# Attention block: the wait for the side bank's readers moved behind the values, and every maximum taken one place later

**Profile.** One profiled execution on the slowest core, in us unless ns is written; L12 is line 12 of the kernel. 1 busy time (PEld: TensorE's weight loads), 2 busy tenths in 40 slices (PEclk: granted clock), 3 DMA queues, 4 the chain that ended last, 5 costly groups with the idle time before them and its releaser, 6 DMA issues.

```text
span 3905.3 us, 66323 instructions
## 1 busy us (share of the span) xinstructions
PE 3519.3 (90%) x23852; PEld 1454.4 (37%) x23852; DVE 2775.3 (71%) x2791; ACT 1987.9 (51%) x2413; POOL 2733.3 (70%) x1407
## 2 busy tenths in 40 slices
PE   2888999999999999999999999999999999999996
PEld 1333333333333333333333333343333343333332
DVE  7677777777777777777777777777777777777772
ACT  1354555555555555555555555555555555554443
POOL 1366777777777777777777777777777777776775
PEclk9899999999999999999999999999999999999998
DMA  2111112112112112112112112112112112111112
GB/s 88 28 34 50 50 50 66 50 50 67 50 50 66 51 50 66 50 50 67 50 50 66 50 51 66 50 50 66 51 50 66 50 50 66 50 50 55 39 52 73
DMA packets 215376, 213.04 MB, mean 55 GB/s; under 512 B 122080, under 2 KB 122336, under 8 KB 215008
## 3 DMA queue, kind: packets, MB, share of 16 engines
q1 hardware_dynamic: 215008, 208.37, 18.8%
HBM read 173.15 MB, written 34.61 MB: 53 GB/s over the span
## 4 chain that ended last, share of the span: by engine, by line
PE 80%; DVE 9%; issue 5%; ACT 3%; POOL 2%; DMA 1%; DVEq 0%; SPq 0%; POOLq 0%
PE pv L490 24%; PE side L411 9%; PE maxes L458 8%; PE side L413 8%; PE side L412 8%; PE score L476 4%; PE score L474 4%; PE score L472 4%; PE side L423 3%; PE side L425 3%; PE side L424 3%; DVE k_lo L830 2%; DVE q_lo L834 2%; DVE neg_max L840 2%; ACT q_hi L607 2%
## 5 line engine op out<-in xcount | busy, mean ns | idle before, releaser
L941 POOL TENSOR_TENSOR key_sums_all<-key_sums_all,prob_all 128x1024 f32<-128x1024 f32 x768 | 1808.6, 2355 | 606.8 <-ACT prob_all L623 565.7
L840 DVE TENSOR_REDUCE neg_max<-maxes 128x2 f32<-128x1024 f32 x1018 | 1248.1, 1226 | 995.1 <-PE maxes L458 969.9
L623 ACT ACTIVATE prob_all<-prob_all,exp_bias 128x1024 f32<-128x1024 f32 x1024 | 1162.8, 1147 | 875.0 <-DVE prob_all L856 871.9
L856 DVE TENSOR_TENSOR prob_all<-score,shift 128x1024 f32<-128x1024 f32 x1024 | 1201.6, 1215 | 14.5 <-DMA shift<-neg_rows 8.7
L490 PE MATMUL pv<-prob_all,v 128*64 128x512 f32 x4096 | 996.2, 607 | 179.5 <-DVE k_lo L830 90.9
L938 POOL TENSOR_TENSOR key_sums_all<-prob_all 128x1024 f32<-128x1024 f32 x128 | 301.2, 2353 | 396.4 <-ACT prob_all L623 396.4
L490 PEld LDWEIGHTS pv<-prob_all,v 128*64 128x64 f32 x4096 | 252.6, 136 | 661.7 <-issue 409.1
L458 PE MATMUL maxes<-k_hi,q_hi 64*128 64x512 f16 x2036 | 415.8, 405 | 90.0 <-ACT q_hi L607 58.4
L472 PE MATMUL score<-q_hi,k_hi 64*128 64x512 f16 x2048 | 392.9, 379 | 4.0 <-DVE prob_all L856 4.0
L476 PE MATMUL score<-q_hi,k_lo 64*128 64x512 f16 x2048 | 393.7, 380 | 0.0
L474 PE MATMUL score<-q_lo,k_hi 64*128 64x512 f16 x2048 | 393.4, 380 | 0.0
(11 more groups left out here) (112 smaller groups left out, 3484.8 us busy)
## 6 DMA issues: line engine op xcount, KB each, us to landing
shift<-neg_rows SPq DMA_DIRECT2D x256, 256.0 KB, 4.2
denom<-inverse_sums SPq DMA_DIRECT2D x256, 128.0 KB, 2.9
x_res<-in_x SPq DMA_DIRECT2D x128, 256.0 KB, 4.5
out_y<-y_tile SPq DMA_DIRECT2D x128, 256.0 KB, 2.0
x_norm<-in_x SPq DMA_DIRECT2D x58, 512.0 KB, 5.1
z_cols<-z_rows SPq DMA_DIRECT2D x256, 2.0 KB, 2.1
prob_all<-in_L_conv_qkv_w SPq DMA_DIRECT2D x3, 1024.0 KB, 12.3
o_hi<-in_x SPq DMA_DIRECT2D x4, 512.0 KB, 5.2
```

Of the source, the lines that this page charges most:

```text
L623: act.activation(prob[u % SLOTS], prob[u % SLOTS], ACT.Exp, bias=exp_bias[:, 0:1], scale=SCALE).then_inc(s_exp, 1)
L840: dve.tensor_reduce(neg_max[qh][:, :, j, kh], bank[:], AX_X, ALU.max, negate=True).then_inc(s_maxed, 1)
L856: dve.tensor_tensor(prob[u % SLOTS], score[u % 2][:], shift[qh][:], ALU.add).then_inc(s_sub, 1)
L941: pool.tensor_tensor(acc, acc, prob[u % SLOTS], ALU.add).then_inc(s_pool, 1)
```

**Starting point.**

- median of three runs: 3905.0 us (3904.32 to 3905.81)
- profiled execution: time, span: 3907.09 us, 3905.3 us
- TensorE busy: 3519.3 us, 90%
- VectorE busy: 2775.3 us, 71%
- GpSimd busy: 2733.3 us, 70%
- ScalarE busy: 1987.9 us, 51%
- granted TensorE clock, mean: 0.991 of full
- chain that ended last: TensorE 80%, VectorE 9%, issue 5%, ScalarE 3%
- `shift` from `neg_rows`, issue to landing: 4.2 us median, 256 KB, 256 times

**Task.**

```python
# x (16, 512, 32, 32), 8 heads of 64, L = 1024, 32 groups
h = group_norm(x, norm_w, norm_b)
qkv = jnp.einsum('oc,bcl->bol', qkv_w, h.reshape(B, C, L)) + qkv_b[None, :, None]
q, k, v = ...                       # (B, 8, L, 64) each
attn = jax.nn.softmax(jnp.einsum('bnqd,bnkd->bnqk', q, k) * scale, axis=-1)
h = jnp.einsum('bnqk,bnkd->bnqd', attn, v)
h = jnp.einsum('oc,bcl->bol', proj_w, h) + proj_b[None, :, None]
return h.reshape(B, C, H, W) + x
```

**Change tried.** In a block without a grouped product the wait for the last reader of `side` stands directly ahead of the side product, behind the values and the second maximum tile. (With a grouped product, in blocks 2 and 4, it stays ahead of the values, since that product writes `side` there.) One maximum tile fewer is taken ahead of the first pair, so every later one stands one place later: the first maximum of the next pair is the second of block 3, and the eighth of a half is the first of blocks 3 and 7, where `neg_both` now follows it. VectorE's order goes with it.

```diff
--- before.py
+++ after.py
@@ -72,7 +72,7 @@
     K0, K1, Q0, Q1, V0, V1, O0, O1 = range(8)
 
     FIRST = ((0, K0), (0, K1), (0, Q0), (0, Q1), (0, V0), (0, V1), (1, K0))
-    MAXES_AHEAD = 10
+    MAXES_AHEAD = 9
 
     x_tiles = x.rearrange("b (t p) h w -> (b t) p (h w)", p=P)
     out_tiles = out.rearrange("b (t p) h w -> (b t) p (h w)", p=P)
@@ -459,6 +459,19 @@
                                    k_hi[par][r, kh * HALF : (kh + 1) * HALF], start=True, stop=True)
                 mm.then_inc(s_max, 1)
 
+            def maximum(t, par, b, e, qkv):
+
+                n = t.at(2 * LT, MAXES_AHEAD + 2 * b + e)
+                step = MAXES_AHEAD - LT + 2 * b + e
+                if step < 8:
+                    max_tile(n, par, 1, step)
+                elif qkv:
+                    if step == 8:
+                        pe.wait_ge(s_qkhi, t.at(4, 4 + 3))
+                    if step == 16:
+                        pe.wait_ge(s_qkhi, t.at(4, 4 + 4))
+                    max_tile(n, 1 - par, step // 8 - 1, step % 8)
+
             def scores(t, par, u):
 
                 qh, kt = divmod(u, LT)
@@ -512,25 +525,11 @@
             def pair(t, par, before, qkv, ahead, norm, proj):
                 for b in range(BLOCKS):
                     u = 2 * b
-                    n = t.at(2 * LT, MAXES_AHEAD + 2 * b)
-                    measured = b < 3 or qkv
-                    step = 2 + 2 * b
-                    if step < 8:
-                        of_max = (par, 1, step)
-                    elif step < 16:
-                        of_max = (1 - par, 0, step - 8)
-                    else:
-                        of_max = (1 - par, 1, step - 16)
-                    if measured:
-                        if b == 3:
-                            pe.wait_ge(s_qkhi, t.at(4, 4 + 3))
-                        if b == 7:
-                            pe.wait_ge(s_qkhi, t.at(4, 4 + 4))
-                        max_tile(n, of_max[0], of_max[1], of_max[2])
+                    maximum(t, par, b, 0, qkv)
                     scores(t, par, u)
                     scores(t, par, u + 1)
                     grouped = norm and b in (2, 4)
-                    if grouped or side_groups(t)[b]:
+                    if grouped:
                         side_read(*side_before(t, b))
                     if grouped and b == 2:
                         group_product(t + AHEAD)
@@ -542,10 +541,11 @@
                     elif before:
                         values(t - 1, 1 - par, 2 * LT - 2)
                         values(t - 1, 1 - par, 2 * LT - 1)
-                    if measured:
-                        max_tile(n + 1, of_max[0], of_max[1], of_max[2] + 1)
+                    maximum(t, par, b, 1, qkv)
                     if side_groups(t)[b]:
                         target, group = side_groups(t)[b]
+                        if not grouped:
+                            side_read(*side_before(t, b))
                         if group in (K1, K0):
                             pe.wait_ge(s_hlo, target.of_image().at(1, CT))
                         if group == O0:
@@ -870,24 +870,24 @@
             for n in range(8, MAXES_AHEAD):
                 reduce_max(n, 1, n - 8, max_banks[n % 3])
 
+            def maximum(t, b, e, qkv):
+
+                step = MAXES_AHEAD - LT + 2 * b + e
+                if step < 8 or qkv:
+                    reduce_max(t.at(2 * LT, MAXES_AHEAD + 2 * b + e), 0 if 8 <= step < 16 else 1, step % 8)
+                if step == 7:
+                    max_columns(t, 1)
+                if step == 15 and qkv:
+                    max_columns(t + 1, 0)
+
             def pair(t, par, before, qkv, ahead, norm, proj):
                 for b in range(BLOCKS):
-                    n = t.at(2 * LT, MAXES_AHEAD + 2 * b)
-                    step = 2 + 2 * b
-                    qh = 0 if 8 <= step < 16 else 1
-                    measured = b < 3 or qkv
-                    if measured:
-                        reduce_max(n, qh, step % 8)
+                    maximum(t, b, 0, qkv)
                     if b > 0 and side_groups(t)[b - 1] and side_groups(t)[b - 1][1] < V0:
                         side_low(*side_groups(t)[b - 1])
                     shifted(t, 2 * b)
                     shifted(t, 2 * b + 1)
-                    if measured:
-                        reduce_max(n + 1, qh, step % 8 + 1)
-                    if b == 2:
-                        max_columns(t, 1)
-                    if b == 6 and qkv:
-                        max_columns(t + 1, 0)
+                    maximum(t, b, 1, qkv)
                     if b == 1 and before:
                         inverses(t - 1)
                     if norm and b == 0:
```

**Forecast.** TensorE was taken to bound the loop. Removing waits of 90.9 + 88.6 + 58.4 = 238 us gave 3667 us; with 20 to 30 us returned, the forecast was 3688 us, range 3660 to 3745.

**After the run.** New time over old: 0.9378, so faster.

The changed kernel takes 3662.56 us (3660.22 to 3666.54, 4 runs) against 3905.4 us beside it: 242.8 us less, ratio 0.9378, 95% interval 0.9367 to 0.9389. The forecast was 3688 us, with a range of 3660 to 3745.

The account below looks back on a forecast made before the run.

Parts of the forecast that it names:

- the wait for q_hi: Once a pair block 3's first maximum waits for ScalarE's q_hi copy; moved behind the values, its 58.4 us should go.
- The four waits for k_lo and q_lo: Four times a pair TensorE waits ahead of the values for VectorE's side bank reads; 90.9 + 88.6 us should vanish.
- The sum of 238 us: TensorE's removed idle time, 90.9 + 88.6 + 58.4 us; 3667 us if nothing comes back.
- The give-back of 20 to 30 us: Later neg_both makes VectorE wait about half to one us twice a pair; 0.3 to 0.5 us a pair returns to TensorE.
- the one maxima bank: VectorE's work in the four low-part blocks fits under one block of TensorE, so this bank stays just ahead.
- The way to the slower side: Broadcasts land over 4 us late each pair behind residual loads, every delay reaching TensorE: about 3925 us; slower given 0.04.

**Why the prediction was right.**

The main cause of the 242.8 us is that TensorE no longer stands still while ScalarE and VectorE read the side bank: with that wait moved alone the kernel was 196.3 us faster. The later maxima, which took away the wait for q_hi, brought the rest. The loop is bound by TensorE alone (busy 96% of the changed kernel's span, 54.10 of 54.10 us in a pair), so each idle stretch taken from it comes off the time.

**The four waits for k_lo and q_lo: right.** These are the waits, four in each pair of heads, until VectorE has read the side bank for the low part of K or Q. They were forecast to vanish because 2.28 us of matmuls (the values and one maximum) now stand in front of waits that cost 0.8 us. They did: with this wait moved and the order of the maxima left alone the kernel took 3710.3 us, 196.3 us less. With the wait only half as far back, behind the values of one key tile, it took 3677.0 us, so what counts is that about 0.9 us of other work covers it. The rest of the distance is worth 14.4 us, because with the wait there the readers end just behind the point where the second tile's values could start: in three of the four blocks of a pair the eight value matmuls took 2.06, 2.09 and 2.17 us instead of 1.94.

**The wait for q_hi: right, but only together with the other part.** The first maximum of the next pair was to move behind the values and so no longer wait for ScalarE's copy, 58.4 us. It doesn't wait any more: from the kernel with the readers' wait moved alone to the whole change the profiled span fell by another 46.9 us, which is about the 58.4 us and 0.07 us for each of the 63 waits, less the 15.5 us given back (see below). With the maxima moved alone, though, the time was 3872.3 us, only 34.3 us less. The wait for q_hi went, but the readers' waits grew by 30.7 us, from 179.5 to 210.2: neg_both now stood on VectorE ahead of the low part that TensorE was waiting for (one such wait grew from 0.68 to 1.02 us), and for q_lo ScalarE's late copy may have a share. In the whole change those readers are off TensorE's path, so that growth costs nothing.

**The sum of 238 us: too small by 21.6 us.** It added idle times as recorded. The end of the last matmul ahead of a wait is booked as busy, though without the wait its successor would have started within it: 1.16 us from start to start with the wait, 0.31 us without, 0.78 us recorded. TensorE's busy time fell from 3519.3 to 3497.7 us at an equal number of matmuls, and by 20.0 us where only the reader waits went (243 of them, 0.08 us each).

**The give-back of 20 to 30 us: right in kind, too large.** The forecast was that the later neg_both would bring shift half a microsecond to one late for the first subtraction that needs it, twice a pair, and that a part of this would reach TensorE. The lateness was 0.48 and 1.45 us in the pair shown: from neg_both to the issue of the broadcasts it took 2.82 and 2.73 us, where the forecast had taken 2.04 us from the one half that it read (the other half of that kernel took 2.91 us). VectorE waited 121.9 us in all, but only 15.5 us of idle time came back on TensorE: 10.1 us at the one maxima bank, which was forecast to stay just ahead, and 6.7 us for o_lo (the low part of the attention output, made by GpSimd for the output projection), less some small gains. Neither part of the change brings this alone. With the wait moved alone VectorE waited 9.0 us for shift and the bank cost TensorE no more than before (25.9 us); with the maxima moved alone it was 31.6 us and 28.2 us; with both it is 121.9 us and 36.0 us. TensorE's matmuls waited for o_lo in neither of the two. That the wait for o_lo follows from the late shift in particular isn't shown.

**The 25 us between 3688 and 3663** are the 21.6 us left out and about 5.5 us too much given back (21 us in the forecast, 15.5 measured), less some 2 us by which medians and profiled spans differ. The mechanism was right; these two sizes were off, the first by far the more.

**The way to the slower side: a real cliff, one place further on.** Broadcasts landing over 4 us late in each pair, behind the residual loads, would, it said, make the change worthless. They didn't land late: 4.3 us from issue to landing against 4.2 before. But with every maximum taken one place later still, and neg_both with it, shift came 5 us late twice a pair and the kernel took 4240.3 us. VectorE's 12 us of slack in a pair doesn't help there. In one half its late subtraction holds up the reduction behind it, which frees the one maxima bank: TensorE stood 3.58 us. In the other it holds up ScalarE's exponential, behind which ScalarE empties the value bank that TensorE wants next (o_raw): TensorE stood 3.07 us. It then lost time a second way: behind both of these idle stretches the granted clock fell to 0.50, and over the kernel TensorE's busy time grew by 173.6 us for the same matmuls. The changed kernel has about 0.5 to 1.5 us of lateness and pays almost nothing; 5 us cost 578 us.

The Trainium skill, "TensorE: Matmul & The Clock Gate", section "Wait — 56ns, not 53.3ns?", gives 426.7 ns from start to start of 512-column matmuls at 1.2 GHz and 215.7 ns at 2.4 GHz. The traces agree: score matmul pairs of the slow stretch last 0.63 us and start 0.42 to 0.43 us apart (1532.46, 1532.88, 1533.31), and in the fast one they last 0.38 us and start 0.21 to 0.22 us apart.

**What to carry to other kernels.**

Put a wait for another engine's read of a shared PSUM bank directly ahead of the instruction that overwrites the bank, with at least as many microseconds of unrelated matmuls in front of it as the wait cost; beyond that, more distance bought little here (14.4 of 242.8 us). Price a removed TensorE wait by start-to-start times with and without it, not by the idle column. Before delaying a producer, count the slack of its longest round trip (here reduction, DRAM, broadcast): the first place of delay was nearly free, the second cost 578 us. And test the parts of a change alone before trusting the sum: alone they gave 196.3 and 34.3 us, together 242.8.

**What was not expected of the hardware.**

- A wait's idle time is under-recorded by 0.07 to 0.08 us: the last score matmul ahead of the values is shown for 0.38 us, where without a wait the values start 0.31 us behind its start. The Trainium skill, "Perfetto Trace Analysis", section "Tensor Engine Instruction (MATMUL, LD_WEIGHTS)", says that TensorE's shown end times are estimated and not observed; that fits the 21.6 us of busy time that went with the waits.
- A semaphore wait that ends ahead of a weight load need not appear as a matmul wait at all. With the wait between two tiles' values the weight load came behind 0.78 us of idle time, the list of matmul waits showed nothing, and the values' busy time rose by 20.9 us.
- After 3.07 us without matmuls, in a stretch in which TensorE had been busy 8.40 of 8.40 us and then 3.17 of 3.30 us, the granted clock read 0.96 for the first 1.01 us of new work and then 0.50, the 1.2 GHz level, for some 3 us. After 3.58 us without matmuls it read 0.50 for 5 us. Over the kernel with the latest maxima TensorE's busy time was 173.6 us longer for the same 23852 matmuls. The waits for k_lo, q_lo and q_hi in the kernel before, of at most 1.0 us between 500 and 3300 us, left the clock at 1.00.
